# Linear attention as one interleaved loop of 64x64 tiles, in a four-layer network on one core

## The chip, the core and the metric

The kernel runs on one core of a Trainium2 chip. A core has five engines that work side by side and meet only at semaphores: TensorE (PE in the profile; its weight loads are PEld), VectorE (DVE), ScalarE (ACT), GpSimd (POOL) and SyncE (SP), which issues most of the DMAs. TensorE writes into PSUM, eight banks of 128 partitions by 512 float32 values; the other data lie in SBUF, 128 partitions wide. The metric is the device time of one execution in microseconds. The kernel before took 12747.61 us (median of three runs, 12746.17 to 12761.95).

## What is computed

The input is 32 images of 64 channels and 56x56 = 3136 positions. Four blocks follow one another: a quantised convolution block, a Mamba block, linear attention with a routed feed-forward, and window attention with a mixture of eight experts. The change concerns the third. Cut to what matters, for one image `x` (3136 tokens of 64 channels):

```python
xa = layernorm(x)                            # over the channels
q, k, v = split(xa @ W_qkv + b_qkv)
q2 = (q - mean(q)) ** 2;  k2 = (k - mean(k)) ** 2       # means over the channels
k2 = l2_normalize(k2 / (sum(k2, channels) + 1e-7), over the positions)
q2 = l2_normalize(q2 / (sum(q2, channels) + 1e-7), over the channels)
attn = v + q2 @ (k2.T @ v) / sqrt(3136)
t1 = x + attn @ W_out + b_out
xb = layernorm(t1)
w  = xb @ wr + br                            # router weight of each token
m  = w where w is among the 1567 largest of the image, else 0
t2 = t1 + xb + m * (gelu(xb @ w1 + b1) @ w2 + b2)
```

All values are float32. The kernel takes each reciprocal root as an exponential of minus half a logarithm.

## The kernel before

Two images make a pair: their 2 x 64 channels fill the 128 partitions. A pair's 3136 positions are worked through in seven chunks of 448 columns (`NCH`, `CH`); 16 pairs give 112 chunks. Weights for both images stand in block-diagonal 128x128 matrices, so each product of the attention uses the whole array, half of it on zeros. Each engine runs its own written-out program; it waits on counting semaphores and takes its instructions strictly in order.

`linear_attention` goes through each pair in two passes, since the key-value matrix `kv` needs all positions before the first output. Pass one, per chunk: centre (`LayerNorm.centre`, L1523, a product with `I - mean`), square on ScalarE (L1528), mean of squares (L1533), logarithm and exponential for the reciprocal root (L1538, L1541), scale on VectorE (L1545), query product (L1638) with its square (L1694), key and value products (L1610) with bias add (L1727), square (L1681), channel sum (L1734), reciprocal and scale (L1736 to L1740), Gram product (L1619), which gives in one `pG` both the key norms and the key-value matrix, and the query's norm: fourth power on GpSimd (L1788), mean (L1649), logarithm and exponential (L1701, L1704), product on GpSimd (L1790). Then the key norms scale the matrix (L1761 to L1769). Pass two, per chunk: query product with `kv` and value product into one bank (L1656, L1657), copy with bias (L1713), output product (L1662), residual (L1774), the same normalisation again on the residual, skip sum `t1 + xb` on GpSimd (L1793) and router product (L1674, copied at L1720). The engines' waits at the head of each pair let pass one of the next pair begin only when pass two of this pair is drained. SyncE loads whole pairs two ahead and stores `xb`, `t1 + xb` and the router's row per pair.

`route_tokens` (one block on VectorE) picks the tokens from the stored router rows. `routed_ffn` loads `xb` and `t1 + xb` per pair and runs two products a chunk (L1927 on 64x128 tiles, L1935 on 128x64 tiles) with a gelu between them (L1959), a weighting on VectorE (L1972) and a sum on GpSimd (L1983). `prepare_tokens` makes the constants ahead of all this. The expert stage, later, already centres on 64x64 tiles (L2306, L2314): `rows(img)` and `rows(half)` pick one of four quarters of the array, with the two images as rows and two halves of the chunk's columns as bands of the output, and the bank chosen by the operand's rows.

Of the kernel before, what the change touches and what calls it, by code (L numbers as in the profile page):

```python
# [29 lines left out]
P = 128  # L30
# [1433 lines left out]
def prepare_tokens(nc, S):  # L1464

    st, pe_s = S.sem("tok_step"), S.sem("tok_pe")
    S.consts = S.sb("consts", [P, 2], F32)
    S.eps, S.tiny = S.consts[:, 0:1], S.consts[:, 1:2]
    S.identb = S.sb("identb", [P, P], BF16)
    S.bkv_rep = S.sb("bkv_rep", [GT, 2, 4 * C], F32)  # L1470
    with nc.psum_tensor("tok_ps", [P, 512], F32) as ps, nc.Block() as block:
        @block.tensor
        def _(pe):
            pe.matmul(ps[0:GT, 0:4 * C], S.ones[0:1, 0:GT], S.bkv[:, :], start=True, stop=True).then_inc(pe_s, 1)

        @block.vector
        def _(v):
            s = Step(st)
            s.on(v.memset(S.eps, LN_EPS))
            s.on(v.tensor_copy(S.identb[:, :], S.ident[:, :]))  # L1480
            s.on(v.memset(S.tiny, TINY))
            v.wait_ge(pe_s, 1)
            for h in range(2):
                s.on(v.tensor_copy(S.bkv_rep[:, h, :], ps[0:GT, 0:4 * C]))
            s.done(v)


def two_back(t, c, n=2):

    return NCH * t + max(c - n + 1, 0)  # L1490
# [57 lines left out]
def linear_attention(nc, S, x_pairs, xb_pairs, s_pairs, w_rows):  # L1548
# [6 lines left out]
    NKV = 2 * NCH  # L1555
    Q_SCALE, K_SCALE = 2.0 ** 24, 2.0 ** 40
    KV_FACTOR = math.sqrt(Q_SCALE) * math.sqrt(K_SCALE) / math.sqrt(HW)
    (q_ps, q2_r, q4_r, s4_ps, lq_r, rq_r, q2n_r, kv_ps, kvb_r, ksq_r, kdst, k2_r, gram, n2_r, ln2_r, rn_r, kvn_r, nst,
     at_ps, at_r, o_ps, t1_r, s_r, w_ps, w_r, zr) = (S.count(f"la_{x}") for x in (
         "q_raw", "q2", "q4", "q4_sum", "q4_log", "q_rnorm", "q2n", "kv_raw", "kv_bias", "k_sq", "k_step", "k2", "gram",  # L1560
         "k_norm2", "k_log", "k_rnorm", "kv_normed", "k_nstep", "attn_raw", "attn", "out_raw", "t1", "s", "w_raw", "w", "zero"))
    loaded, stored = S.counts("la_loaded", 2), S.counts("la_stored", 2)
    with ExitStack() as ctx:
        def sb(name, shape, dt=F32):
            return ctx.enter_context(nc.sbuf_tensor(f"la_{name}", shape, dt))

        x, xb, t1 = (sb(n, [P, 2, HW]) for n in ("x", "xb", "t1"))
        xa, q2n = (sb(n, [P, HW]) for n in ("xa", "q2n"))
        q2, q4, rq, at = (sb(n, [P, 2, CH]) for n in ("q2", "q4", "rq", "at"))
        lq = sb("lq", [P, CH])  # L1570
        kvt, ksq, ks = sb("kvt", [GT, 2, 4, P]), sb("ksq", [GT, 2, 4, C]), sb("ks", [GT, 2, 4])
        diag, n2, kvn = sb("diag", [P, C]), sb("n2", [P, 4]), sb("kvn", [P, P])
        pX, pS, pK = ([ctx.enter_context(nc.psum_tensor(f"la_{n}{i}", [P, 512], F32)) for i in range(2)]
                      for n in ("pX", "pS", "pK"))
        pQ, pG = (ctx.enter_context(nc.psum_tensor(f"la_{n}", [P, 512], F32)) for n in ("pQ", "pG"))
        na, nb = LayerNorm(S, sb, "la_na", pX, pS[0]), LayerNorm(S, sb, "la_nb", pK, pS[0])

        def cols(c):
            return slice(CH * c, CH * c + CH)

        def kv_before(t, c, j):

            return NKV * t + max(2 * c + j - 1, 0)

        start_counts(nc, S)
        block = ctx.enter_context(nc.Block())

        @block.sync
        def _(sp):
            def load(t, b):  # L1590
                sp.dma_start(x[:, b, :], S.pair(x_pairs, t)).then_inc(loaded[b], 16)

            def store(t, half, b):
                sp.wait_ge(nb.out, NCH * t + NCH + 1)
                sp.dma_start(S.pair(xb_pairs, t), xb[:, b, :]).then_inc(stored[b], 16)
                sp.wait_ge(s_r, NCH * t + NCH + 1)
                sp.dma_start(S.pair(s_pairs, t), t1[:, b, :]).then_inc(stored[b], 16)
                sp.wait_ge(w_r, NCH * t + NCH + 1)
                sp.dma_start(S.pair(w_rows, t), x[0:2, b, :]).then_inc(stored[b], 16)
                sp.wait_ge(stored[b], 48 * half + 49)  # L1600

            load_and_store(sp, S.NP, load, store)

        @block.tensor
        def _(pe):
            def kv(t, c, j):
                pe.wait_ge(kvb_r, kv_before(t, c, j) + 1)
                for i in range(2):
                    o = CH * c + GT * (2 * j + i)
                    mm = pe.matmul(pK[j][0:GT, 4 * C * i:4 * C * i + 4 * C], xa[:, o:o + GT], S.wkv[:, :], start=True, stop=True)  # L1610
                mm.then_inc(kv_ps, 1)

            def grams(t, c):
                for j in range(2):
                    pe.wait_ge(k2_r, NKV * t + 2 * c + j + 2)
                    for i in range(4):
                        first, last = c == 0 and j == 0 and i < 2, c == NCH - 1 and j == 1 and i >= 2
                        r = slice(C * (i % 2), C * (i % 2) + C)
                        mm = pe.matmul(pG[r, 0:P], kvt[:, j, i, 0:C], kvt[:, j, i, :], start=first, stop=last)  # L1619
                    mm.then_inc(gram, 1)  # L1620
# [1023 lines left out]
```

## Time and profile before

| | us |
|---|---|
| median of three runs | 12747.61 |
| profiled execution | 12749.1 |
| its span | 12747.2 |
| mean granted clock of TensorE | 0.937 of full |
| linear attention, from its first load's issue to the router's load | 1596.4 |
| routing | 203.7 |
| routed feed-forward, products only | 401.6 |

The page of the profile gives the busy time of the engines over the whole span (TensorE 81%, VectorE 72%, ScalarE 59%, GpSimd 57%) and in 40 slices of 319 us; the linear attention lies in slices 23 to 28. Its chain of work that ended last reaches back only into the last two stages, so this stage has to be read from the views by stage, by line, by waits and by time. In the timeline the duration of a group of matmuls ends with a modelled end that overlaps the next group: from start to start is the time that a group costs when the engine is full. "xN" counts instructions; a float32 product makes two.

### The profile page before, as it was taken

What the parts mean: (1) busy time and instruction counts of PE and PEld (TensorE: products, weight loads), DVE (VectorE), ACT (ScalarE), POOL (GpSimd) and SP (SyncE); (2) the same over time, 40 slices, a digit from 0 to 9 for tenths busy, and PEclk for the clock granted to TensorE, in tenths of its full rate; (3) what the DMA queues carried; (4) which work ended last, traced back from release to release, by engine and by line L of the source; (5) the groups of instructions that cost most, each with busy time, mean ns of one, the idle gap of its engine ahead of it and who ended that gap; (6) DMA issues with size and microseconds to landing.
All of it is one profiled execution on the core that took longest, in us unless ns stands there. A gap on an engine that the chain in (4) does not pass through costs nothing. (4 is left out here: it accounts for less than half of the span.)

```text
span 12747.2 us, 141965 instructions
## 1 busy us (share of the span) xinstructions
PE 10305.9 (81%) x38876; PEld 4240.4 (33%) x38876; DVE 9214.0 (72%) x12854; ACT 7488.6 (59%) x13124; POOL 7244.4 (57%) x6458
## 2 busy tenths in 40 slices
PE   2635888888888888888888888882888877888888
PEld 1312333333333333333333344441344542222222
DVE  7977999999999999999999544446134434444444
ACT  1366666676666666666676444441555555555555
POOL 2305888888888888888888422220222223444445
PEclk9868999999999999999999999996998888999999
DMA  3345555555555455454554111110721114544554
GB/s 140 126 172 173 177 173 174 169 170 174 172 170 173 167 177 170 168 172 172 173 176 168 70 60 46 46 46 22 251 104 51 41 51 96 126 116 115 124 118 115
DMA packets 259274, 1691.75 MB, mean 133 GB/s; under 512 B 38129, under 2 KB 59774, under 8 KB 203134
## 3 DMA queue, kind: packets, MB, share of 16 engines
q1 hardware_dynamic: 254132, 1681.85, 41.1%
q8 instruction: 322, 5.28, 0.2%
q14 instruction: 426, 3.49, 0.1%
q10 hardware_dynamic: 4394, 1.13, 0.0%
HBM read 1440.40 MB, written 216.76 MB: 130 GB/s over the span
## 5 line engine op out<-in xcount | busy, mean ns | idle before, releaser
L1446 POOL TENSOR_TENSOR mb_hC<-mb_state,mb_C 128x448 f32<-128x448 f32 x3584 | 4024.0, 1136 | 813.1 <-DVE mb_state L1267 789.1
L1374 PE MATMUL mb_pY<-mb_hC,ident 128*128 128x448 f32 x7168 | 3266.7, 542 | 0.8 <-POOL mb_hC L1446 0.8
L1267 DVE TENSOR_TENSOR_SCAN mb_state<-mb_dA,mb_state,mb_pB 128x448 f32<-128x448 f32 x2688 | 3037.9, 1135 | 1.0
L1150 ACT ACTIVATE mb_dA<-mb_delta,Aneg 128x448 f32<-128x448 f32 x3136 | 1970.6, 657 | 464.3 <-DVE mb_delta L1242 409.6
L1251 DVE TENSOR_TENSOR mb_pB<-mb_pB,mb_du 128x448 f32<-128x448 f32 x3136 | 1914.3, 610 | 8.7 <-PE mb_pB L1365 7.5
L2521 POOL TENSOR_TENSOR me_t<-me_t,me_y 128x448 f32<-128x448 f32 x896 | 1050.0, 1172 | 1218.3 <-DVE me_y L2510 1218.3
L1365 PE MATMUL mb_pB<-mb_bc,sel_bc 96*128 96x448 bf16 x3136 | 1113.2, 355 | 630.4 <-DVE mb_state L1267 626.4
L2411 ACT ACTIVATE me_hid<-me_pH,moe_b 128x448 f32<-128x448 f32 x1792 | 1034.1, 631 | 912.4 <-PE me_pH L2357 912.0
L1374 PEld LDWEIGHTS mb_pY<-mb_hC,ident 128*128 128x128 f32 x7168 | 1371.0, 191 | 382.1 <-issue 264.2
L2510 DVE SCALAR_TENSOR_TENSOR me_y<-me_pY,moe_b,me_cwide 128x448 f32<-128x448 f32 x896 | 611.6, 683 | 1134.1 <-PE me_pY L2366 1117.6
L2366 PE MATMUL me_pY<-me_hid,moe_w 128*64 128x448 f32 x3584 | 892.2, 576 | 212.3 <-ACT me_hid L2411 149.1
L1365 PEld LDWEIGHTS mb_pB<-mb_bc,sel_bc 96*128 96x128 bf16 x3136 | 300.9, 96 | 2277.3 <-issue 2136.9
L2357 PE MATMUL me_pH<-me_x,moe_w_centred 64*128 64x448 f32 x3584 | 932.9, 599 | 0.0
L2175 POOL TENSOR_TENSOR wa_e<-wa_e,band 128x288 f32<-128x288 f32 x352 | 296.2, 863 | 829.5 <-ACT wa_e L2113 829.5
L1144 ACT ACTIVATE mb_pB<-mb_delta,Aneg 128x448 f32<-128x448 f32 x448 | 282.9, 631 | 647.2 <-DVE mb_state L1267 647.0
L1116 ACT ACTIVATE mb_bc<-mb_pJ 96x448 bf16<-96x448 f32 x672 | 358.4, 533 | 426.7 <-PE mb_pJ L1348 398.9
L1437 POOL TENSOR_TENSOR mb_own_dBu<-mb_du,mb_B 128x448 f32<-128x448 f32 x448 | 507.8, 1133 | 2.3 <-DMA mb_B<-mamba_c 2.3
L2357 PEld LDWEIGHTS me_pH<-me_x,moe_w_centred 64*128 64x128 f32 x3584 | 276.4, 188 | 643.9 <-ACT me_hid L2411 578.4
L1267 DVE TENSOR_TENSOR_SCAN mb_state<-mb_dA,mb_pB 128x448 f32<-128x448 f32 x448 | 479.1, 1075 | 0.0
L1793 POOL TENSOR_TENSOR la_t<-la_t,la_xb 128x448 f32<-128x448 f32 x112 | 126.6, 1131 | 556.5 <-DVE la_xb L1545 556.5
L1267 DVE TENSOR_TENSOR_SCAN mb_state<-mb_pB,mb_state,mb_own_dBu 128x448 f32<-128x448 f32 x384 | 437.5, 1139 | 0.0
L1790 POOL TENSOR_TENSOR la_q2n<-la_q,la_rq 128x448 f32<-128x448 f32 x112 | 138.9, 1240 | 520.2 <-ACT la_rq L1704 520.2
(473 smaller groups left out, 17043.0 us busy)
## 6 DMA issues: line engine op xcount, KB each, us to landing
mb_C<-mamba_c SPq DMA_DIRECT2D x896, 896.0 KB, 4.5
me_cwide<-expert_weights SPq DMA_DIRECT2D x224, 896.0 KB, 10.3
mb_B<-mamba_c SPq DMA_DIRECT2D x224, 448.0 KB, 3.7
xe_x<-in_x_dram SPq DMA_DIRECT2D x16, 1568.0 KB, 6.5
dw_x<-in_x_dram SPq DMA_DIRECT2D x16, 1568.0 KB, 9.1
h_conv<-dw_h SPq DMA_DIRECT2D x16, 1568.0 KB, 6.1
hs_h<-h_conv SPq DMA_DIRECT2D x16, 1568.0 KB, 8.1
h_pointwise<-pw_h SPq DMA_DIRECT2D x16, 1568.0 KB, 5.1
```

The costliest lines, as they stand in the source:

```text
L1150: a.activation(dA[:, k % NDA, :], delta[:, g % 2, :], ACT.Exp, scale=S.Aneg[:, n:n + 1]).then_inc(exp_r, 1)
L1251: v.tensor_tensor(wide, wide, du[:, g % 2, :], ALU.mult).then_inc(dbu_r, 1)
L1267: v.tensor_tensor_scan(h[:, n, :], *terms, h[:, n, CH - 1:CH] if g % NCH > 0 else 0.0, ALU.mult, ALU.add)\
L1365: pe.matmul(pB[J % NDB][:, 0:CH], S.sel_bc[:, n - sum(m < n for m in OWN), :], bc[:, g % 2, :], start=True, stop=True).then_inc(b_r, 1)
L1374: pe.matmul(pY[:, 0:CH], S.ident[:, :], prod[:, J % NPR, :], start=False, stop=(n == N_ST - 1)).then_inc(y_r, 1)
L1437: g_eng.tensor_tensor(own[:, k % NOWN, :], du[:, g % 2, :], bs[:, k % len(OWN), :], ALU.mult)\
L1446: g_eng.tensor_tensor(prod[:, J % NPR, :], h[:, n, :], cs[:, n, :], ALU.mult).then_inc(prod_r, 1)
L2357: mm = pe.matmul(pH[s % 2][img][:, 0:CH], S.mw1c[rows(img), e, :], xd[rows(img), t % 2, cols(c)], start=True, stop=True)
L2366: mm = pe.matmul(pY[rows(img), 0:CH], S.mw2[:, e, :], hid[:, s % 2, img, :], start=True, stop=True)
L2411: a.activation(hid[:, s % 2, img, :], pH[s % 2][img][:, 0:CH], ACT.Gelu, bias=S.moe_b1[:, e:e + 1])\
L2510: v.scalar_tensor_tensor(y[:, s % 2, :], pY[:, 0:CH], S.mb2[:, e:e + 1], cwide[:, g % 2, e, :], ALU.add, ALU.mult).then_inc(y_r, 1)
L2521: g.tensor_tensor(t3[:, t % 2, cols(c)], t3[:, t % 2, cols(c)], y[:, s % 2, :], ALU.add).then_inc(acc_r, 1)
```

## The change

The two passes become one loop over `STEPS` = 126 steps. At step s the engines work on chunk s (centre), s-1 (query, key, value), s-2 (Gram) and, ten chunks behind (`D` = 10), on the output of chunk s-10, the residual's normalisation of chunk s-11 and the router of chunk s-13. The normalisations of chunk s and s-11 share one PSUM tile `pN`, one square, one mean product, one logarithm and one exponential. All attention products except the value-output product, the Gram, the key-value selection and the query norm's mean use 64x64 tiles or tiles of 64 rows. The scaled but uncentred `x` is kept (`xs`); centring is folded into the weights (`wq_c`, `wkv_c`, `wvo_c`, `wr_c`, `w1_c`). The value and output weights become one matrix, so the copy with bias (L1713) and the product at L1662 go. The residual `t1` and the scaled `x1` are stored per chunk; the skip sum moves to `routed_ffn`, which centres `x1` again with one full product a chunk and adds it on VectorE. Loads come per chunk. `prepare_tokens` makes the folded weights with seven products. Within step s each engine keeps this order. TensorE: as in the loop below. ScalarE: logarithm and exponential of the query norm (`lq`, `rq`, chunk s-3), once in seven steps the two small ones of the key norm (`n2`), the merged square (`sq`), the router's copy (`wsb`, s-13), the merged logarithm and exponential (`lg`, `rs`), the squares of query and key (`q2`, `ksq`, s-1), once in seven the copy `kvo`. VectorE: sum, add and reciprocal of the key's channels (`ks`, s-2), once in seven `kvn`, the scaled residual `x1` (s-12), the residual `t1` (s-10), two bias adds (`kvt`, s-1), once in seven the key norm. GpSimd: `xs` (s-1), the key's scaling (s-2), the query's (s-3) and its fourth power `q4` (s-2). SyncE: the load of chunk s+4, then, each behind a wait, the stores of `t1` (s-11) and `x1` (s-13).

The semaphores of this stage count from zero instead of from one, so it calls `start_counts` no more.

```diff
 def prepare_tokens(nc, S):
...
+            pe.transpose(ps[0][:, 0:P], S.wv[:, :], S.ident[:, :]).then_inc(pe_s, 1)
+            pe.wait_ge(st, 3)
+            pe.matmul(ps[1][:, 0:P], wvt[:, :], S.woutb[:, :], start=True, stop=True).then_inc(pe_s, 1)
+            pe.matmul(ps[2][:, 0:1], S.woutb[:, :], S.bqv[:, 1:2], start=True, stop=True).then_inc(pe_s, 1)
+            pe.matmul(ps[3][0:1, 0:P], S.bqv[:, 1:2], S.woutb[:, :], start=True, stop=True).then_inc(pe_s, 1)
...
+            pe.wait_ge(st, 18)
+            pe.matmul(ps[5][:, 0:3 * P + 2], S.cent_m[:, :], raw[:, :], start=True, stop=True).then_inc(pe_s, 1)
+            pe.matmul(ps[0][0:GT, :], S.ones[0:1, 0:GT], brow[:, :, :].rearrange("p a b -> p (a b)"), start=True,
+                      stop=True).then_inc(pe_s, 1)
...
+def linear_attention(nc, S, x_pairs, xs_pairs, t1_pairs, w_rows):
...
+            def centre(s):
+                after(pe, log_r, s)
+                a, b = s < G, s - D - 1 >= 0
+                g1 = s - D - 1
+                if a:
+                    pe.wait_ge(x_in[s % XR], 16 * (s // XR + 1))
+                if b:
+                    pe.wait_ge(t1_r, g1 + 1)
+                for src, o in ([(x[:, s % XR, :], 0)] if a else []) + ([(t1[:, g1 % R1, :], HALF)] if b else []):
+                    for half in range(2):
+                        for img in range(2):
+                            mm = pe.matmul(pN[rows(half), img, o:o + HALF], S.cent_m[rows(img), rows(img)],
+                                           src[rows(img), HALF * half:HALF * half + HALF], start=True, stop=True)
+                mm.then_inc(centred, 1)
+            def mean(s):
+                pe.wait_ge(sq_r, s + 1)
+                for img in range(2):
+                    for half in range(2):
+                        mm = pe.matmul(pN[rows(img), half, span(s)], S.mean_m[rows(half), rows(half)],
+                                       sq[rows(half), img, span(s)], start=True, stop=True)
+                mm.then_inc(var_ps, 1)
+            def project(g):
...
+                for half in range(2):
+                    for img in range(2):
+                        mm = pe.matmul(pQ[rows(half), img, 0:HALF], S.wq_c[rows(img), rows(img)],
+                                       xs[rows(img), g % R, HALF * half:HALF * half + HALF], start=True, stop=True)
+                mm.then_inc(q_ps, 1)
+                after(pe, kvb_r, 2 * g)
+                for n in range(NGC):
+                    for img in range(2):
+                        mm = pe.matmul(pK[0:GT, img, P * n:P * n + P], xs[rows(img), g % R, GT * n:GT * n + GT],
+                                       S.wkv_c[rows(img), :], start=True, stop=True)
+                mm.then_inc(k_ps, 1)
...
+            def out(g):
+                pe.wait_ge(kvo_r, g // NCH + 1)
+                pe.wait_ge(q2n_r, g + 1)
+                pe.wait_ge(q2_r, min(g + D - 1, G))
+                for half in range(2):
+                    pe.matmul(pQ[:, half, 0:HALF], S.wvo_c, xs[:, g % R, HALF * half:HALF * half + HALF], start=True, stop=False)
+                for img in range(2):
+                    for half in range(2):
+                        mm = pe.matmul(pQ[rows(img), half, 0:HALF], kvo[rows(half), (g // NCH) % 2, rows(img)],
+                                       q2[rows(half), g % R, HALF * img:HALF * img + HALF], start=False, stop=True)
+                mm.then_inc(o_ps, 1)
+
+            def router(g):
...
+                for j in range(4):
+                    mm = pe.matmul(pS[32 * j:32 * j + 32, 0:GT], S.wr_c[:, :], x1[:, g % R1, GT * j:GT * j + GT], start=True,
+                                   stop=True)
+                mm.then_inc(w_ps, 1)
...
+            for s in range(STEPS):
+                if s <= G + D:
+                    centre(s)
+                if 0 <= s - D < G:
+                    out(s - D)
+                if 0 <= s - D - 3 < G:
+                    router(s - D - 3)
+                if s <= G + D:
+                    mean(s)
+                if 0 <= s - 1 < G:
+                    project(s - 1)
+                if 0 <= s - 2 < G:
+                    grams(s - 2)
+                t, c = divmod(s - 9, NCH)
+                if c == 0 and 0 <= t < S.NP:
+                    pe.wait_ge(kvn_r, 2 * (t + 1))
+                    after(pe, w_r, s - D - 3 + 1)
+                    pe.wait_ge(lq_r, min(s - 2, G))
+                    pe.matmul(pS[:, 0:P], S.halves_m[:, :], kvn[:, :], start=True, stop=True).then_inc(sel_ps, 1)
+                g = s - 2
+                if 0 <= g < G:
+                    pe.wait_ge(q4_r, g + 1)
+                    after(pe, lq_r, g)
+                    after(pe, w_r, s - D - 3 + 1)
+                    if c == 0 and t >= 0:
+                        pe.wait_ge(kvo_r, t + 1)
+                    pe.matmul(pS[:, 0:CH], S.mean_m[:, :], q4[:, g % 2, :], start=True, stop=True).then_inc(s4_ps, 1)
...
         @block.scalar
...
+                if c == 0 and 0 <= t < S.NP:
+                    a.wait_ge(sel_ps, t + 1)
+                    a.activation(kvo[:, t % 2, :], pS[:, 0:P], ACT.Identity).then_inc(kvo_r, 1)
...
         @block.vector
...
+                g = s - D - 2
+                if 0 <= g < G:
+                    after(v, x1_out[g % R1], 16 * (g // R1))
+                    after(v, w_ps, g - R1 + 1)
+                    v.wait_ge(rstd_r, s)
+                    v.tensor_tensor(x1[:, g % R1, :].rearrange("p (h n) -> p h n", h=2),
+                                    t1[:, g % R1, :].rearrange("p (h n) -> p h n", h=2), rs[:, (s - 1) % 2, :, HALF:CH],
+                                    ALU.mult).then_inc(x1_r, 1)
...
 def routed_ffn(nc, S, xs_pairs, t1_pairs, m_rows, t2_pairs):
...
+            def centre(t, b, c):
+                pe.wait_ge(s_r, two_back(t, c) + 1)
+                pe.matmul(pC[c % 2][:, 0:CH], S.cent_m[:, :], xb[:, b, cols(c)], start=True, stop=True).then_inc(c_ps, 1)
...
+                            centre(t, b, i)
...
+                        v.wait_ge(c_ps, g + 2)
+                        v.tensor_tensor(s[:, b, cols(c)], pC[c % 2][:, 0:CH], s[:, b, cols(c)], ALU.add).then_inc(s_r, 1)
...
+                        g.wait_ge(s_r, NCH * t + c + 2)
```

## Rows read from the trace of the kernel before

**Rows 1.** By stage: length, busy time of each engine (instructions), clock, DMA share, GB/s.
```profile
7126.90:8723.30 1596.40, 1326.12 (x4928) 645.22 (x4928) 732.45 (x1537) 782.63 (x1489) 366.08 (x336) 0.94 0.12 49
...
8948.60:9350.20 401.60, 378.92 (x1786) 130.78 (x1784) 76.57 (x112) 248.00 (x449) 126.88 (x112) 1.00 0.72 236
```

**Rows 2.** Timeline, TensorE, both passes: start, duration, line, operation, tiles, shape, count.
```profile
7343.55 1.09 PE L1619 MATMUL la_pG<-la_kvt 112*64 112x128 f32 x16
7344.57 1.02 PE L1649 MATMUL la_pS<-la_q,mean_m 128*128 128x448 f32 x2
7345.43 0.92 PE L1523 MATMUL la_pX<-la_x,cent_m 128*128 128x448 f32 x2
...
7352.67 0.92 PE L1523 MATMUL la_pX<-la_x,cent_m 128*128 128x448 f32 x2
...
7407.50 0.92 PE L1523 MATMUL la_pK<-la_t,cent_m 128*128 128x448 f32 x2
...
7411.55 0.92 PE L1662 MATMUL la_pQ<-la_at,wout_blk 128*128 128x448 f32 x2
7412.30 0.92 PE L1523 MATMUL la_pK<-la_t,cent_m 128*128 128x448 f32 x2
```

**Rows 3.** Waits of the stage: waiting engine and line, releaser, total us, times, longest.
```profile
DVE la_xb L1545 <- ACT la_la_nb_rstd L1541: 260.8, 112, 3.3
...
PEld la_pQ L1638 <- DVE la_xa L1545: 196.4, 112, 2.5
```

**Rows 4.** Timeline of TensorE in the expert stage, columns as in rows 2.
```profile
11300.31 0.61 PE L2306 MATMUL me_pN<-me_t,cent_m 64*64 64x224 f32 x8 [0.43 <-DVE me_rstd L2482]
11300.85 0.97 PE L2366 MATMUL me_pY<-me_hid,moe_w 128*64 128x448 f32 x4
11301.75 1.02 PE L2357 MATMUL me_pH<-me_x,moe_w_centred 64*128 64x448 f32 x4
11302.70 0.61 PE L2314 MATMUL me_pN<-me_sq,mean_m 64*64 64x224 f32 x8
```

**Rows 5.** ScalarE by line: busy us, mean ns; last, a line's min/median/max ns.
```profile
L1538 ACT ACTIVATE la_la_nb_log<-la_pS,consts 128x448 f32<-128x448 f32 x112 | 71.1, 634 | 20.3 <-PE la_pS L1533 20.3
...
L1541 ACT ACTIVATE la_la_nb_rstd<-la_la_nb_log 128x448 f32<-128x448 f32 x112 | 64.5, 576 | 10.6 <-ACT la_la_nb_log L1538 0.4
...
L1528 ACT ACTIVATE la_la_nb_sq<-la_pK 128x448 f32<-128x448 f32 x112 | 60.9, 544 | 116.1 <-PE la_pK L1523 116.1
...
L2400 ACT ACTIVATE me_rstd<-me_rstd x16: 2816/2816/2817, 10534.4 to 12561.3; 128x3136 f32<-128x3136 f32 x16
```

**Rows 6.** VectorE by line and shape: busy us, mean ns, idle before.
```profile
L1727 DVE TENSOR_TENSOR la_kvt<-la_pK,bkv_rep 112x512 f32<-112x512 f32 x224 | 147.3, 688 | 126.3 <-PE la_pG L1619 64.6 <-PE la_pK L1610 60.5
...
L1734 DVE TENSOR_REDUCE la_ks<-la_ksq 112x4 f32<-112x256 f32 x224 | 91.8, 410 | 0.0
```

**Rows 7.** Timeline, GpSimd beside VectorE; last, one VectorE line's min/median/max ns.
```profile
7341.10 1.16 POOL L1790 TENSOR_TENSOR la_q2n<-la_q,la_rq 128x448 f32<-128x448 f32 x1 [3.22 <-ACT la_rq L1704]
...
7341.63 0.65 DVE L1736 TENSOR_SCALAR la_ks<-la_ks 112x4 f32<-112x4 f32 x1
...
L2486 DVE TENSOR_TENSOR me_x<-me_t,me_rstd x112: 606/620/1567, 10537.2 to 12574.6; 128x448 f32<-128x448 f32 x112
```

**Rows 8.** Timeline of the weight preparation and the stage's first product.
```profile
7121.11 1.16 PE L1474 MATMUL tok_ps<-bkv,ones 1*112 1x256 f32 x2 [7.35 <-PEq L2530]
...
7122.31 0.76 DVE L1484 COPY bkv_rep<-tok_ps 112x256 f32<-112x256 f32 x2 [0.93 <-PE tok_ps L1474]
...
7133.98 1.86 PE L1523 MATMUL la_pX<-la_x,cent_m 128*128 128x448 f32 x2 [11.71 <-DMA la_x<-x_mamba]
```

**Rows 9.** Timeline of TensorE in the routed feed-forward, columns as in rows 2.
```profile
9103.44 1.77 PE L1927 MATMUL ff_pH<-ff_xb,ffn_w 64*128 64x448 f32 x8
...
9106.80 1.77 PE L1927 MATMUL ff_pH<-ff_xb,ffn_w 64*128 64x448 f32 x8
```

**Rows 10.** Timeline of TensorE at the start of the expert stage, after idle time.
```profile
10506.96 1.03 PE L2306 MATMUL me_pN<-me_t,cent_m 64*64 64x224 f32 x8 [8.47 <-DMA me_t<-t_attn]
```

More of the change, by code:

```diff
@@ L1602, in _, with load, store_w @@
-            load_and_store(sp, S.NP, load, store)
+            def load(g):
+                after(sp, t1_r, g - XR + 1)
+                sp.dma_start(x[:, g % XR, :], S.pair(x_pairs, g // NCH)[:, CH * (g % NCH):CH * (g % NCH) + CH])\
+                    .then_inc(x_in[g % XR], 16)
+            def store_w(t):
+                sp.wait_ge(w_r, NCH * (t + 1))
+                dst = w_rows[bass.ds(t, 1), :, :].rearrange("a i (c j n) -> (a i) c j n", j=4, n=GT)
+                for j in range(4):
+                    sp.dma_start(dst[:, :, j, :], wsb[32 * j:32 * j + 2, t % 2, :, :]).then_inc(w_out[t % 2], 16)
@@ new lines, in _ @@
+            for g in range(4):
+                load(g)
+            for s in range(STEPS):
+                if s + 4 < G:
+                    load(s + 4)
+                g = s - D - 1
+                if 0 <= g < G:
+                    sp.wait_ge(t1_r, g + 1)
+                    sp.dma_start(S.pair(t1_pairs, g // NCH)[:, CH * (g % NCH):CH * (g % NCH) + CH], t1[:, g % R1, :])\
+                        .then_inc(t1_out[g % R1], 16)
+                g = s - D - 3
+                if 0 <= g < G:
+                    sp.wait_ge(x1_r, g + 1)
+                    sp.dma_start(S.pair(xs_pairs, g // NCH)[:, CH * (g % NCH):CH * (g % NCH) + CH], x1[:, g % R1, :])\
+                        .then_inc(x1_out[g % R1], 16)
+                    if g % NCH == 0 and g > 0:
+                        store_w(g // NCH - 1)
@@ L1604, in _ @@
+            store_w(S.NP - 1)
+            for i in range(R1):
+                sp.wait_ge(t1_out[i], 16 * ((G - 1 - i) // R1 + 1))
+                sp.wait_ge(x1_out[i], 16 * ((G - 1 - i) // R1 + 1))
+            for i in range(2):
+                sp.wait_ge(w_out[i], 64 * (S.NP // 2))
         @block.tensor
         def _(pe):
[L1606 to L1611, printed above, removed]
@@ new lines, in grams @@
+            def grams(g):
+                pe.wait_ge(k2_r, g + 1)
+                if g % NCH == 0:
+                    after(pe, kvn_r, 2 * (g // NCH))
+                for n in range(NGC):
+                    for img in range(2):
+                        k = NGC * img + n
+                        mm = pe.matmul(pG[rows(img), 0:P], kvt[:, g % 2, k, 0:C], kvt[:, g % 2, k, :],
+                                       start=(g % NCH == 0 and n == 0), stop=(g % NCH == NCH - 1 and n == NGC - 1))
+                mm.then_inc(gram, 1)
```

410 lines of the change are left out of this document (200 added, 210 removed).

## Prediction

> **What bounds the kernel now.** I read three views in this order. First the busy time by stage: the linear attention runs from the issue of its first load to the issue of the router's load, 1596.4 us, 12.5% of the span. No engine is full: TensorE 1326 us, ScalarE 783, VectorE 732, GpSimd 366; its granted clock is 0.94 of full [rows 1]. The routed feed-forward, the other stage that changes, has TensorE busy 379 of 402 us at full clock: it is TensorE-bound. Then the timeline of TensorE inside an image pair. The first pass issues one centring product (L1523) every 7352.67 - 7345.43 = 7.24 us, the second every 7412.30 - 7407.50 = 4.80 us [rows 2]. Per chunk that is 12.04 us, 1348 us for 112 chunks; the other 248 us lie at the 16 turns between passes and pairs, where the pipelines drain. Then the waits of the stage: TensorE's query product waits 196 us for VectorE's normalised chunk, and VectorE 261 us for ScalarE's reciprocal root [rows 3]. The passes are rings of hand-overs in which TensorE holds the largest share, and drains lie between them.
>
> **The new step, on TensorE.** The change makes one loop of 126 steps (112 chunks, ten apart, and the tail), and each of the 102 full steps does one chunk of each pass. I price its TensorE work from start to start of neighbouring groups, so that a change of tile shape is inside each price. Eight instructions on 64x64 tiles with 224 columns take 0.54 us (L2306 to L2366); four of 64x128 with 448 columns 0.95, four of 128x64 0.90 [rows 4]. Sixteen of 112x64 with 128 columns take 1.02 us (L1619 to L1649), two full ones of 448 columns 0.86 with the change of shape (L1649 to L1523) and 0.75 without one (L1662 to L1523) [rows 2].
> - centre, 16 instructions on 64x64 tiles (both passes): twice 0.54, less one change of shape: 1.0
> - out: four full ones of 224 columns (the 896 columns of the 0.86) and eight on 64x64 tiles (0.54): 1.35
> - router, eight on 128x32 tiles with 112 columns: no row; above nothing, below the 0.54 of twice the columns; I take 0.45
> - mean, eight on 64x64 tiles with 448 columns, four at a time: as the 0.95
> - query 0.54; key and value, 16 on 64x112 tiles with 128 columns, as the 1.02; Gram 1.02; the query-norm mean 0.86.
>
> Sum 7.19, so **7.2 us a step**. The centring of the next chunk, the output product and the router fill TensorE while ScalarE works; before, each pass waited alone.
>
> Here a rule speaks against the change. The rows show four 64x64 tiles at work together (eight instructions of 224 columns in 0.54 us, where one after another, at the 0.75/4 = 0.19 us that 224 columns take in a full product, they would need 1.5), and some 0.15 to 0.2 us lost at each change of shape: 0.95 and 0.90 for what two at a time would stream in 0.75 [rows 2, 4]. The Trainium skill, page "TensorEngine Tiling (Array Packing)", section "Key Properties", says that a change of tiling mode drains the engine. The step has seven such changes; by rule and row alike 7 x 0.2 = 1.4 us of it are drains, and they are already in the sum.
>
> **The other engines in a step.** ScalarE: 544 ns for a square of 448, 634 for a logarithm, 576 for an exponential, and (2816 - 576)/2688 = 0.83 ns for each further element [rows 5]. The merged normalisations work on 896 elements at once: square 0.92, logarithm 1.01, exponential 0.95; with the query's logarithm 0.63, exponential 0.58 and square 0.63, the key's square of 512 (0.60) and the router's 112 (0.35) that is 5.7 us. VectorE: two bias adds of 0.69, the residual much the same, its reduction at most 0.82 (twice 0.41), scaling 0.62, small steps 0.6: 4.1 us [rows 6, 7]. GpSimd: four products of at most 1.16 x 512/448 = 1.33: under 5.3 [rows 7]. So TensorE is the bound. Two rings must close inside a step. From the query-norm mean over the query's logarithm, exponential and the square (0.63 + 0.58 + 0.92, with 0.4 of hand-overs 2.5) to the next mean, beside 2.8 of centre, out and router: 0.3 spare. And from the key product over the bias adds (1.38), the key square (0.60), the same three (2.13) and mean, query and key products (2.51), with 0.5 of hand-overs: 7.1. So the step can hardly fall below 6.8, even with cheaper pieces.
>
> **The stage.** 102 x 7.2 = 734. The ten filling steps lack out, router and half of centre and mean, and wait for ScalarE: 0.2 + 0.63 + 0.58 + 0.54 + 0.2 + 0.54 + 1.56 + 1.02 + 0.86 = 6.1, the first two less: 55. The tail, 12 steps of 3.5 (half centre, out, router, half mean, hand-overs): 42. Once in seven chunks the key norm passes through one more chain, and the next query-norm mean waits for a copy (kvo) that stands behind the key square on ScalarE: about 1.4, with two small logarithms before the square 0.5, so 1.9; 16 x 1.9 = 30. First load, from the stage's start at 7126.9 to the first product at 7133.98: 7 [rows 1, 8]; last stores 11. The loads move into chunks, issued four steps ahead on SyncE's queue behind waits for the residual and the scaled chunk of the step before; with more than 20 us in hand against the 7 of that first load they cost nothing while the step exceeds 2 us. Sum 879, so 1596 - 879 = 717 less. The fill is paid once, where each of the 16 pairs paid its turns.
>
> **What comes back.** The routed feed-forward must now centre each chunk itself: one product on full tiles (0.75 for its columns) as one more change of shape. Its chunk takes 9106.80 - 9103.44 = 3.36 us for 16 instructions that stream two at a time in 3.0, so 0.18 a change [rows 9]: 0.93 x 112 = 104. VectorE's extra add (0.69) has 2.5 us idle beside it a chunk. At the pairs' starts TensorE waits for ScalarE, which can hide 0 to 10: I take +100, bounds 75 and 115. The weight preparation, 2 us now (7121.11 to 7123.07) [rows 8], becomes a chain of seven products, some 20 copies and eight small loads: the copies at 0.1 to 0.7, two products of 386 and 512 columns on a cold engine; +2 to +12, I take +7.
>
> The profiled run took 12749.1 (span 12747.2 and 1.9 around it), 1.5 above the median of the runs, less than the sum resolves: 12749.1 - 717 + 100 + 7 = **12140 us**.
>
> **Rivals.**
> 1. The port: VectorE's small scalar step takes 0.65 us while a GpSimd product runs (0.17 otherwise), its end falling on that product's end, and a product of two SBUF operands 0.62 at the median and 1.57 at most [rows 7]. After the change GpSimd works up to 5.3 us in a step of 7.2, before 366/112 = 3.3 in a chunk of 14, and VectorE's scaling of the residual (two SBUF operands) stands between reduction and residual. Both delays together, 0.48 + 0.95, push the residual past the point where the query product takes its bank; 0.75 of it shows: step 7.95, time 12140 + 77 = 12220. Against it: GpSimd's product starts only when VectorE's reciprocal ends, so VectorE is usually first. The Trainium skill, "GPSIMD Engine Reference", section "8. Key points", states such contention for VectorE instructions in a 2-port mode or with two SBUF inputs; the rows agree in kind.
> 2. The passes interleave in program order, not in time: some wait (the shared query bank, the shared pS) closes a ring through both. At worst a step is a filling and a tail step, 6.1 + 3.5 = 9.6: 12140 + 102 x 2.4 = 12385. Halfway it is 12260. For it: in-order engines that each take several waits a step; against: each has 0.3 us or more spare above.
> 3. Slower: the quarter tiles run one after another here. Then 8 instructions of 224 columns take 8 x 0.19 = 1.5 us, the mean twice that: centre 3.2, out 0.86 + 1.5, router 0.8, mean 3.1, query 1.5, key and value 1.9, Gram 1.02, norm 0.86: step 14.7, stage 879 + 102 x 7.5 + 40 = 1684, net 1684 - 1596 + 107, so 12945. It decides from a step of 13.2 us, (1596 - 107 - 145)/102. Against it stands the 0.54 of the expert stage, where each row of tiles writes its own bank, as all these products do in the new code.
> 4. The clock: at the start of the expert stage the same eight 64x64 instructions last 1.03 us instead of 0.61, after idle time, at half clock [rows 10]. Should TensorE not hold 2.4 GHz here, the step becomes 7.2 x 1.03/0.61 = 12.2: stage 879 + 510 + 45 = 1434, 12690 in all. Against: 1.00 granted in the feed-forward on half tiles [rows 1], and fewer gaps here than before.
>
> **Chances.** Forecast, step 6.7 to 7.6: 0.57; port 0.20; passes in series 0.16; tiles one after another 0.03; clock 0.04. The range takes in the low ends (step 6.8, feed-forward +75, preparation +2: 12070), the port and most of the series: 12060 to 12320. Runs of this kernel can tell 0.2% (25 us) from no change: faster 0.95, within 0.02 (a clock low for longer than rival 4 has it), slower 0.03.
>
> **What would show it.** In the profile after: a stage of about 880 us with TensorE over 90% busy and its clock near 1; centre products 7.2 us apart; the first matmul of mean without idle time before it; the feed-forward about 500 us; VectorE's scaling at 0.62. A step near 8 with that scaling over 1 us is the port; idle time before the query or out product is rival 2; 64x64 groups of 1.5 us are rival 3, a granted clock near 0.5 rival 4. I would be wrong if TensorE's sum isn't the bound.

## The result and the profile after

The changed kernel takes 12122.66 us (median of four runs, 12112.33 to 12132.69), the kernel before 12754.78 beside it: ratio 0.9507, 95% interval 0.9484 to 0.953. The forecast was 12140. The profiled execution took 12112.33. Of all the runs reported here one, of the version with the value product ahead of the centring, took 30926.74 us at a granted clock of 0.48; it is left out of the figures.

By stage, columns as in [rows 1]: the linear attention, then the feed-forward's products.

```profile
7123.30:7999.60 876.30, 812.35 (x9752) 469.71 (x9752) 435.10 (x865) 618.28 (x978) 499.02 (x448) 0.99 0.27 90
...
8226.00:8705.00 479.00, 479.00 (x2010) 164.74 (x2008) 136.88 (x223) 247.52 (x449) 124.89 (x111) 1.00 0.61 198
```

The linear attention fell from 1596.2 to 876.3 us (from its first load's issue to the router's load), with TensorE busy 93% of it at a granted clock of 0.99. The feed-forward, from its first load's issue to its last store's, grew from 422.7 to 503.3; the weight preparation, to the attention's first load, from 6.0 to 8.9. That is -719.9 + 80.6 + 2.9 = -636.4, all but 0.4 of the change in the profiled time (12749.1 to 12112.33).

A plain step of the loop on TensorE, in the timeline of the kernel after (columns as in [rows 2]):

```profile
7612.04 0.61 PE L1706 MATMUL la_pN<-la_x,cent_m 64*64 64x224 f32 x8
7612.47 0.56 PE L1706 MATMUL la_pN<-la_t,cent_m 64*64 64x224 f32 x8
7612.96 1.02 PE L1749 MATMUL la_pQ<-la_xs,token_w 128*128 128x224 f32 x4
7613.91 0.61 PE L1752 MATMUL la_pQ<-la_q,la_kvo 64*64 64x224 f32 x8
7614.45 0.40 PE L1762 MATMUL la_pS<-la_x,wr_centred 128*32 128x112 f32 x8
7614.78 0.98 PE L1714 MATMUL la_pN<-la_sq,mean_m 64*64 64x448 f32 x8
7615.58 0.56 PE L1723 MATMUL la_pQ<-la_xs,token_w 64*64 64x224 f32 x8
7616.07 1.13 PE L1729 MATMUL la_pK<-token_w,la_xs 64*112 64x128 f32 x16
7617.13 1.09 PE L1740 MATMUL la_pG<-la_kvt 112*64 112x128 f32 x16
7618.16 1.02 PE L1792 MATMUL la_pS<-la_q,mean_m 128*128 128x448 f32 x2
7619.11 0.61 PE L1706 MATMUL la_pN<-la_x,cent_m 64*64 64x224 f32 x8
```

No group has an idle time in brackets: the step of 7.07 us is TensorE's work end to end. One step in seven, where a pair's key norm is due, is long. All engines' timeline of one, on the lines that matter:

```profile
7596.47 1.04 POOL L1907 TENSOR_TENSOR la_kvt<-la_ksq,la_ks 112x512 f32<-112x512 f32 x1 [1.42 <-DVE la_ks L1856]
...
7597.41 1.67 DVE L1868 TENSOR_TENSOR la_x<-la_t,la_rstd 128x448 f32<-128x448 f32 x1
...
7597.47 1.13 POOL L1912 TENSOR_TENSOR la_q<-la_q,la_rq 128x448 f32<-128x448 f32 x1
...
7597.74 0.98 PE L1714 MATMUL la_pN<-la_sq,mean_m 64*64 64x448 f32 x8
...
7599.12 0.68 DVE L1875 SCALAR_TENSOR_TENSOR la_t<-la_pQ,b_out_value,la_x 128x448 f32<-128x448 f32 x1
7599.95 0.61 PE L1723 MATMUL la_pQ<-la_xs,token_w 64*64 64x224 f32 x8 [1.22 <-DVE la_t L1875]
...
7602.57 0.49 PE L1784 MATMUL la_pS<-la_kvn,halves_m 128*128 128x128 f32 x2
7604.06 0.99 PE L1792 MATMUL la_pS<-la_q,mean_m 128*128 128x448 f32 x2 [1.00 <-ACT la_kvo L1840]
...
7604.82 0.62 DVE L1868 TENSOR_TENSOR la_x<-la_t,la_rstd 128x448 f32<-128x448 f32 x1
...
7604.99 1.35 POOL L1907 TENSOR_TENSOR la_kvt<-la_ksq,la_ks 112x512 f32<-112x512 f32 x1 [2.87 <-DVE la_ks L1856]
```

This step (7595.00 to 7604.98) is 9.97 us. The query product waits 1.22 for the residual `t1`, which stands behind a scaling (L1868) that took 1.67 us instead of 0.62 beside GpSimd's products; the query-norm mean waits 1.00 for the copy `kvo`. In the plain step that follows, VectorE is first by 0.17 us, and GpSimd's product pays (1.35 instead of 1.04).

One plain step, from 7251.24, falls out of the pattern. It has no key norm and takes 8.40 us:

```profile
7252.71 1.04 POOL L1907 TENSOR_TENSOR la_kvt<-la_ksq,la_ks 112x512 f32<-112x512 f32 x1 [1.42 <-DVE la_ks L1856]
7252.90 2.42 DVE L1868 TENSOR_TENSOR la_x<-la_t,la_rstd 128x448 f32<-128x448 f32 x1 [0.27 <-issue]
...
7256.06 0.61 PE L1723 MATMUL la_pQ<-la_xs,token_w 64*64 64x224 f32 x8 [1.10 <-DVE la_t L1875]
```

VectorE, idle for 0.27 without a wait that the profile shows, came 0.19 us after GpSimd's product of the keys. Its scaling ended only after that product and the next (which ended at 7254.84), and the query product waited 1.10 for the residual.

### The profile page after: what moved, and what is told of

It reads as the page before. It is cut to its first block and busy times, and to the rows that moved or that the text cites. A ratio compares the mean times of both kernels' runs of the same rounds, so it can differ in the third digit from the quotient of the medians.

```text
span 12110.6 us, 151066 instructions
## 1 busy us (share of the span) xinstructions
PE 9901.6 (82%) x43935; PEld 4099.9 (34%) x43935; DVE 8979.5 (74%) x12311; ACT 7320.5 (60%) x12613; POOL 7375.6 (61%) x6570
## 5 line engine op out<-in xcount | busy, mean ns | idle before, releaser
L2116 POOL TENSOR_TENSOR ff_s<-ff_s,ff_y 128x448 f32<-128x448 f32 x112 | 126.7, 1132 | 618.0 <-DVE ff_y L2104 618.0
L2499 PEld LDWEIGHTS me_pY<-me_hid,moe_w 128*64 128x64 f32 x3584 | 182.3, 138 | 740.7 <-DVE me_y L2643 473.1
```

Source lines behind the costliest of these rows:

```text
L2499: mm = pe.matmul(pY[rows(img), 0:CH], S.mw2[:, e, :], hid[:, s % 2, img, :], start=True, stop=True)
```

## The experiments

Step lengths are from centre to centre on TensorE; "stage" is from the first load's issue to the router's load. Where no number of runs is given it is one run; five of the changed kernel lie between 12097.29 and 12115.29 us, so the readings go by step and stage and not by whole times. The theory: a plain step is TensorE's sum, quarter tiles and changes of shape together; the long step holds two separate waits; the feed-forward pays for its centring alone. Rivals: a ring through ScalarE sets the step, the quarter tiles bring little, the long step is one chain.

**The changed kernel again**, as the yardstick.

> The changed kernel once more, as the yardstick of this set: 12120 us within 15. Its linear attention takes 876 us, a plain step 7.06 us, and the step in which a key-value matrix is finished (once in seven, s = 7t + 9) 9.97 us, 2.9 more.

12109.12 us (five runs), ratio 0.9491 (0.9478 to 0.9504); stage 876.4, steps 7.06 and 9.97 as before.

**The copy early.** TensorE's selection product moves from behind the Gram to behind the mean, ScalarE's `kvo` from behind the key square to ahead of the query's square.

```diff
-                if 0 <= s - 1 < G:
-                    project(s - 1)
-                if 0 <= s - 2 < G:
-                    grams(s - 2)
...
                     pe.matmul(pS[:, 0:P], S.halves_m[:, :], kvn[:, :], start=True, stop=True).then_inc(sel_ps, 1)
+                if 0 <= s - 1 < G:
+                    project(s - 1)
+                if 0 <= s - 2 < G:
+                    grams(s - 2)
```

> Only the selection product moved behind the mean and its copy (kvo) ahead of the query square on ScalarE. Theory of two waits: the query-norm mean waits no more for the copy (1.46 us) and the product (0.3) falls into the idle time before the query product: long step 8.2, stage 850 us. Rival (port): another wait takes its place, long step above 9.2.

12098.88 us; long step 8.52 (8.2 expected), stage 855.1. The wait for `kvo` is gone, that for the residual stays (10.7 us in 13 waits).

**The residual first.** In long steps VectorE adds `t1` before it scales `x1`.

```diff
-                g = s - D - 2
-                if 0 <= g < G:
+                def scaled(g):
...
+                if c and 0 <= s - D - 2 < G:
+                    scaled(s - D - 2)
                 g = s - D
...
+                if not c and 0 <= s - D - 2 < G:
+                    scaled(s - D - 2)
```

> The other half of the pair of edits alone: in the long step (once in seven) VectorE adds the residual to its chunk before it scales the next one; TensorE's and ScalarE's order stay. Two separate waits (my theory): the 1.22 us in which the query product waits for that residual go, the 1.0 us in which the query-norm mean waits for the copy kvo stay: long step 9.97 - 1.22 = 8.75 us, stage 876 - 15 x 1.22 = 858, about 18 us less time in all. Rival, one chain (the late residual makes the key norm and so the copy late, so that mending it mends both): long step under 8 us, 30 us or more. Second rival, the scaling delays the key product's bias adds instead: no gain, long step 9.5 or more. Plain steps 7.06 in each.

12091.22 us; long step 8.52 (8.75 expected), stage 856.1; only the wait for `kvo` is left (13.0 us in 13). Mending one wait, then, does not mend the other. Each edit took 1.45, more than its wait. For the copy that is the wait of 1.00 and the selection product's group beside it. For the residual, mean to query product is 2.21 from start to start in the long step and 0.80 in the plain one, 1.41 more, of which the view marks 1.22 as idle.

**Both edits.**

> Both orders changed: key-value selection and its copy early, and in that step the residual ahead of the scaled chunk on VectorE. Theory (two waits of in-order engines, 1.46 us for the copy with 0.3 for the product, 1.2 for the residual, make up the 2.9 us): the long step falls from 9.97 to 7.1 to 7.4, the stage by about 40 us to 836, time 12080. Rival (GpSimd's port alone, which slows VectorE whatever the order): the long step stays above 9, time within 15 of the changed kernel.

12077.26 us (five runs), ratio 0.9467 (0.9454 to 0.948); stage 842.9, no wait of TensorE left, long step 7.64 (7.1 to 7.4 expected). It is 0.58 above the plain one, which the selection product costs; alone, each edit had hidden that product in the other wait, so the gains (1.45 and 1.45) do not add up to 2.33.

**The port apart.** Instead of an edit of VectorE's order, GpSimd's query scaling (L1912) waits in long steps until VectorE's scaling is done.

```diff
                     g_.wait_ge(rq_r, g + 1)
+                    if (s - 9) % NCH == 0 and 0 <= s - D - 2 < G:
+                        g_.wait_ge(x1_r, s - D - 1)
                     g_.tensor_tensor(q2[:, g % R, :], q2[:, g % R, :], rq[:, g % 2, :], ALU.mult).then_inc(q2n_r, 1)
```

> In the long step alone (once in seven) GpSimd's query scaling waits until VectorE has scaled its chunk; nothing is taken away or put in another order on VectorE. If the shared port is what stretches that scaling to 1.67 us there, it takes 0.62 again, the residual comes in time for the query product, and the long step falls from 9.97 to the 8.52 that changing VectorE's order gave, 20 us less time. Rival, the scaling is long for another reason (it follows the key norm, or it reads a late operand): 1.67 and 9.97 stay. Second rival, the wait delays GpSimd's next products and so the query-norm mean: long step above 9.97.

12095.94 us; long step 8.94, stage 862.0. The timeline of such a step, and VectorE's scaling in the view by line (min/median/max ns):

```profile
7582.83 0.63 DVE L1868 TENSOR_TENSOR la_x<-la_t,la_rstd 128x448 f32<-128x448 f32 x1
...
7583.61 1.13 POOL L1914 TENSOR_TENSOR la_q<-la_q,la_rq 128x448 f32<-128x448 f32 x1 [0.67 <-DVE la_x L1868]
...
7584.32 0.61 PE L1723 MATMUL la_pQ<-la_xs,token_w 64*64 64x224 f32 x8 [0.18 <-DVE la_t L1875]
```
```profile
L1868 DVE TENSOR_TENSOR la_x<-la_t,la_rstd x82: 611/615/627, 7252.6 to 7845.8; 128x448 f32<-128x448 f32 x82
```

With GpSimd's query scaling held back, VectorE's takes 0.63 in the long steps too, and the long step loses 9.97 - 8.94 = 1.03, the stretch (1.67 - 0.63) but for 0.01. So it is GpSimd's product that stretches VectorE's. The expected step of 8.52 was too low, as the residual still comes after the scaling (0.18 of wait left). The odd plain step, before the stretch of this view, is not held back: the scaling takes 2.42 there again and the step 8.39.

**The 64x64 products first.** On top of both edits, the output's products with `kvo` come ahead of the full value product, right behind the centring: one change of shape fewer.

```diff
-                for half in range(2):
-                    pe.matmul(pQ[:, half, 0:HALF], S.wvo_c, xs[:, g % R, HALF * half:HALF * half + HALF], start=True, stop=False)
...
-                                       q2[rows(half), g % R, HALF * img:HALF * img + HALF], start=False, stop=True)
...
+                                       q2[rows(half), g % R, HALF * img:HALF * img + HALF], start=True, stop=False)
+                for half in range(2):
+                    mm = pe.matmul(pQ[:, half, 0:HALF], S.wvo_c, xs[:, g % R, HALF * half:HALF * half + HALF], start=False, stop=True)
```

> As both orders changed, and the output's quarter tiles go ahead of its full product, behind the centring's quarter tiles, so that one change of tile shape a step goes. Theory (TensorE's sum with 0.15 to 0.2 us for each change sets the step): plain step 6.87 to 6.92 instead of 7.06, another 15 to 20 us off, time 12062. Rival (the ring over ScalarE and VectorE, worked out as 7.1, sets it): step stays at 7.06, time as with both orders.

12055.66 us (five runs), ratio 0.9456 (0.9443 to 0.9469), the fastest version here; stage 825.7, plain step 6.90, no wait on TensorE. One change of shape is 0.16 us here.

**Value product ahead of the centring** (`out_value`), on top of both edits: behind the query-norm mean, full tiles after full tiles, so two changes fewer.

```diff
+                if 0 <= s - D < G:
+                    out_value(s - D)
                 if s <= G + D:
                     centre(s)
                 if 0 <= s - D < G:
                     out(s - D)
```

> On top of both repairs of the long step: the value product of the output (full tiles) goes ahead of the centring, right behind the query-norm mean (full tiles too), and the output's 64x64 products follow the centring's. Against the changed kernel two of eight changes of shape fall away, where putting the 64x64 products first took away one and gave 0.16 us a step. If a change of shape costs 0.15 to 0.2 us wherever it is: plain step 6.70 to 6.75, about 14 us below the 12055.66 of that version, 12042. Rival, the ring that left the step at 6.60 without the value product closes earlier now, as the centring comes 0.8 us later: the step stays at 6.9 or grows.

12067.03 us (median of five runs), ratio 0.947 (0.9458 to 0.9482): no gain clear of the noise over both edits alone; stage 845.9 instead of 842.9. Plain step 7.17. The timeline of TensorE:

```profile
7606.98 0.61 PE L1706 MATMUL la_pN<-la_x,cent_m 64*64 64x224 f32 x8
...
7608.28 0.40 PE L1765 MATMUL la_pS<-la_x,wr_centred 128*32 128x112 f32 x8
7609.07 0.98 PE L1714 MATMUL la_pN<-la_sq,mean_m 64*64 64x448 f32 x8 [0.39 <-ACT la_sq L1819]
```

Without the wait of 0.39 TensorE's groups come to 6.78, 0.28 under 7.06 for the two changes of shape. But the rival's step came: the later centring makes the square late (ScalarE idles 0.45 before it, for the centring), and the ring centre, square, mean and on to the value product closes at 7.17.

**No value product**, to see how far below TensorE's sum the rings lie.

```diff
-                for half in range(2):
-                    pe.matmul(pQ[:, half, 0:HALF], S.wvo_c, xs[:, g % R, HALF * half:HALF * half + HALF], start=True, stop=False)
```

> The output product leaves out its value part (two full products of 224 columns and the change of shape after them), so the output lacks that part. If TensorE's sum sets the step, the 0.95 us of that group go: plain step 6.1 us, time about 100 us less. If the ring of the prediction (key product, bias adds, key square, logarithm, exponential, square, mean, query product) sets it, the step falls to 6.8 and no further, some 28 us less. Between the two the ring exists and is shorter than I worked out.

12080.78 us; plain step 6.60. The timelines of TensorE and of ScalarE:

```profile
7606.46 1.13 PE L1729 MATMUL la_pK<-token_w,la_xs 64*112 64x128 f32 x16
...
7611.78 0.98 PE L1714 MATMUL la_pN<-la_sq,mean_m 64*64 64x448 f32 x8 [0.58 <-ACT la_sq L1812]
...
7613.07 1.13 PE L1729 MATMUL la_pK<-token_w,la_xs 64*112 64x128 f32 x16
```
```profile
7609.10 0.63 ACT L1835 ACTIVATE la_ksq<-la_kvt 112x512 f32<-112x512 f32 x1 [0.30 <-DVE la_kvt L1881]
7609.63 0.62 ACT L1799 ACTIVATE la_lq<-la_pS,consts 128x448 f32<-128x448 f32 x1
7610.34 0.58 ACT L1802 ACTIVATE la_rq<-la_lq 128x448 f32<-128x448 f32 x1
7610.82 0.90 ACT L1812 ACTIVATE la_sq<-la_pN 128x896 f32<-128x896 f32 x1
```

The third case: TensorE has 0.58 idle before the mean, so its sum is 6.02 here, and the ring of the prediction, key product, bias adds, key square, then three operations without idle, mean, query, key product, takes 6.60.

**The query product twice.**

```diff
-                for half in range(2):
-                    for img in range(2):
...
+                for again in range(2):
+                    for half in range(2):
+                        for img in range(2):
...
```

> The query product is issued twice, four more products on 64x64 tiles with 224 columns and no further change of shape; all else as in the changed kernel. If TensorE sets the step with quarter tiles four at a time, four such products are half of the 0.54 us of the eight in the expert stage, or at most the 0.49 of the query group: plain step 7.06 + 0.27 to 0.49 = 7.33 to 7.55 us, time 30 to 55 us more. If TensorE has slack in a step: 7.06 and no difference. If quarter tiles ran one after another, 4 x 0.19: 7.8 us, 80 us more.

12147.32 us; plain step 7.44, stage 918.9. Four more products on 64x64 tiles cost 0.38, between the ends: TensorE has no slack, and the quarters work at once.

**Full tiles** for centring and mean.

```diff
-                            mm = pe.matmul(pN[rows(half), img, o:o + HALF], S.cent_m[rows(img), rows(img)],
...
+                    mm = pe.matmul(pN[:, k, 0:CH], S.cent_m[:, :], src, start=True, stop=True)
...
-                        mm = pe.matmul(pN[rows(img), half, span(s)], S.mean_m[rows(half), rows(half)],
...
+                    mm = pe.matmul(pN[:, k, 0:CH], S.mean_m[:, :], sq[:, k, :], start=True, stop=True)
```

> Centring and mean of the merged normalisations go back to full tiles of 128x128 (two products of 448 columns each in place of 16 and 8 products on 64x64 tiles); the layout of their bank follows, the rest stays. By columns at the 0.75 us that 448 take on full tiles, centre goes from 0.92 to 1.5 us and mean from 0.80 to 1.5, less two changes of shape that fall away (norm mean to centre, centre to out; 0.1 to 0.2 each): plain step 7.06 + 1.28 - 0.3 = 8.05 us, stage about 875 + 100, time near 12220. Rival 1, a change of shape costs so much that the quarter tiles bring little: step 7.4 or less, time 12150 or less. Rival 2, the step is set by the ring through ScalarE, and TensorE has slack: 7.06.

12236.68 us; plain step 8.40, stage 1002.9. The timeline of TensorE:

```profile
7647.55 0.91 PE L1704 MATMUL la_pN<-la_x,cent_m 128*128 128x448 f32 x2
7648.30 0.92 PE L1704 MATMUL la_pN<-la_t,cent_m 128*128 128x448 f32 x2
7649.05 0.92 PE L1744 MATMUL la_pQ<-la_xs,token_w 128*128 128x224 f32 x4
...
7650.77 1.77 PE L1710 MATMUL la_pN<-la_sq,mean_m 128*128 128x448 f32 x4
7652.47 0.61 PE L1718 MATMUL la_pQ<-la_xs,token_w 64*64 64x224 f32 x8
```

Centre 1.50 (0.92 on quarters), mean 1.70 (0.80): the quarter tiles are worth 1.34 us a step here. The expectation let two changes of shape fall away, but full tiles bring a new one between mean and query product. By groups the 0.35 between 8.05 and 8.40 closes. Mean and query come to 0.25 more than the 1.50 of the columns and the 0.49 of the query group before: the new change. The two that fell away gave 0.10 each (value product and query-norm mean 0.85, before 0.95), not 0.15. So a change of shape has no one price here: 0.10 to 0.25 us by place.

The long step stayed, though. One of this run, from its first group to the next step's:

```profile
7595.57 0.92 PE L1704 MATMUL la_pN<-la_x,cent_m 128*128 128x448 f32 x2
...
7604.71 0.99 PE L1787 MATMUL la_pS<-la_q,mean_m 128*128 128x448 f32 x2 [0.99 <-ACT la_kvo L1835]
7605.54 0.92 PE L1704 MATMUL la_pN<-la_x,cent_m 128*128 128x448 f32 x2
```

It is 9.97 as before, with the plain step 1.34 longer; only the wait for `kvo` is left (12.0 us in 12). It is 9.97 as well without the value product, where the plain step fell to 6.60 (three others, of 11.0 to 12.8, lie where the granted clock fell, in one to 0.50, that is 1.2 GHz, after steps in which TensorE idled 0.58). With the query product twice it is 10.35, longer by the same 0.38 as the plain step. So the long step is not TensorE's sum with two waits added: it is a path of its own. By the timeline it runs from the query-norm mean over ScalarE's query norm and key norm, VectorE's key norm, scaling and residual, the query and key products, the bias adds, the key square and `kvo` to the next query-norm mean. Centre, out, router and mean are not on it; each edit shortened it, until TensorE's sum of 7.64 took over.

**The feed-forward without its centring.**

```diff
-                            centre(t, b, i)
...
-                        v.wait_ge(c_ps, g + 2)
-                        v.tensor_tensor(s[:, b, cols(c)], pC[c % 2][:, 0:CH], s[:, b, cols(c)], ALU.add).then_inc(s_r, 1)
```

> The routed feed-forward leaves out its centring product and the add that puts it into the skip, so its output lacks the centring; linear attention stays as in the changed kernel. Whether the centring alone is what the stage lost: then the steady chunk goes back from 4.31 us to 3.36 and the stage from 503 to 423 us, 80 less. Rival, by the chunk's price alone as the prediction had it, 112 x 0.95 = 106: the stage falls to 397. Second rival, part of the 80 comes from elsewhere (loads, the folded weights): it stays above 435.

12032.9 us; from the first load's issue to the last store's 424.4, 79 less, the chunk 3.36. Steady chunk of the kernel after in the timeline of TensorE, then the waits of the experiment's TensorE between the stage's ends (releaser, total us, times, longest):

```profile
8437.72 1.77 PE L2052 MATMUL ff_pH<-ff_xb,ffn_w_centred 64*128 64x448 f32 x8
8439.42 1.02 PE L2057 MATMUL ff_pC<-ff_xb,cent_m 128*128 128x448 f32 x2
8440.37 1.72 PE L2064 MATMUL ff_pY<-ff_hid,ffn_w 128*64 128x448 f32 x8
8442.03 1.77 PE L2052 MATMUL ff_pH<-ff_xb,ffn_w_centred 64*128 64x448 f32 x8
```
```profile
PE ff_pH L2052 <- DMA ff_m<-router_m: 10.7, 11, 2.1
PE ff_pH L2052 <- ACT ff_hid L2088: 9.2, 16, 1.1
```

The chunk of 4.31 costs 0.95 more than the 3.36 of [rows 9], 106 in all. But TensorE waited 19.9 us at the turns of the pairs for the mask's load and the gelu, as before the change (10.3 and 8.5); in the changed kernel both waits are gone, hidden by the longer chunks. 106 - 20 = 86, 7 more than what was measured. From pair to pair the sum comes closer: seven chunks take 30.0 us in the changed kernel and 24.3 in the experiment where the mask is there in time; 16 x 5.7 = 91, less the mask's 10.7, is 80.

## Why the prediction was right, and which terms missed

- **The bound.** TensorE's sum sets the step, as forecast: no wait in a plain step but one, 0.38 more for four products more, 0.16 less for one change of shape less. By pieces (forecast in brackets): centre 0.92 (1.0), out 1.49 (1.35), router 0.33 (0.45), mean 0.80 (0.95), query 0.49 (0.54), key and value 1.06 (1.02), Gram 1.03 (1.02), query-norm mean 0.95 (0.86): 7.07 against 7.19. The largest misses nearly cancel: the mean was 0.15 too dear, out 0.14 too cheap. Out's value product alone took 0.95, with a change of shape on either side, where the 0.86 of [rows 2] held one. In the 14 long steps the sum is not the bound; the forecast had them as the sum and a wait.
- **Changes of shape.** I counted seven in a step; there are eight, at 0.16 where one was taken out, 1.3 us against the 1.4 forecast (an estimate, as the price went from 0.10 to 0.25 by place). The Trainium skill, "TensorEngine Tiling (Array Packing)", section "Key Properties", has it that a change of mode drains the engine. The 0.16 agrees.
- **The floor.** "The step can hardly fall below 6.8" was 0.2 too high: without the value product the ring closed at 6.60. It lay 0.3 under the best version and decided in no version with the value product.
- **The long step** was the worst miss inside the stage: +2.91 where the prediction had +1.9. It added a wait for `kvo` to TensorE's sum, where a path through ScalarE and VectorE sets the whole step, and it did not see that the port (rival 1) would strike just there: with the key norm ahead of it VectorE starts its scaling while GpSimd already works. Rival 1's counter-argument, VectorE is usually first, held in plain steps (0.62 at the median) but one, where VectorE came 0.19 late and the step took 8.40. 14 long steps of 2.91 are 41, not 30. VectorE's residual add, which has one input in PSUM, stayed at 0.67 to 0.69 throughout. The Trainium skill, "GPSIMD Engine Reference", section "8. Key points", states this contention for VectorE instructions with two SBUF inputs. The trace agrees.
- **The stage** came to 876.3 against 879 by luck in part, because misses cancel: plain steps 102 x 7.06 = 720 (734), long steps 41 (30), first load 2.5 (7), filling 60 with one long step in it (55), tail 43 (42), last stores 9 (11); the rest, 1 us, is single steps off the pattern.
- **The feed-forward**, +100 forecast, +80.6 measured: the step that failed is the price of the turns. The prediction let 0 to 10 us of ScalarE's waits hide; 18.8 did, since the mask's load was waited for too. The chunk's 0.93 measured 0.95. Its 19 are most of the 28 by which 12140 lies above the profiled time.
- **The other rivals.** Passes in series: no wait binds in a plain step but that one. Tiles one after another: a centre of 0.92, not 3.2. The clock: 0.99 granted in the stage.

**The preparation**: +7 forecast, +2.9 measured to the attention's first load. The stage's first load in the kernel before; then the timeline of the kernel after, the preparation's first and last work, the first loads and the stage's first product:

```profile
7127.08 0.81 SPq L1591 DMA_DIRECT2D la_x<-x_mamba  x2
```
```profile
7114.47 0.45 PE L1495 MATMUL tok_ps<-ident,wv_blk 128*128 128x128 f32 x1 [7.34 <-PEq L2663]
...
7122.14 0.69 DVE L1539 COPY bkv_rep<-tok_ps 112x512 f32<-112x512 f32 x1 [1.35 <-PE tok_ps L1503]
...
7123.31 3.68 SPq L1660 DMA_DIRECT2D la_x<-x_mamba  x8
...
7125.85 1.03 PE L1706 MATMUL la_pN<-la_x,cent_m 64*64 64x224 f32 x8 [3.75 <-DMA la_x<-x_mamba]
```

Between the ends that the forecast took, first product and last copy, the preparation grew from 2.0 us to 8.4 (7114.47 to 7122.83): +6.4, close to the +7. What the sum lacked is the gap behind it, 4.0 us before (7123.07 to 7127.08) and 0.5 after (7122.83 to 7123.31): -3.5. The new stage does without `start_counts`, whose block stood in that gap; that this is the reason is not tested. The first product starts 2.5 us after the load's issue (7123.31), where a whole pair's load took the 7 of [rows 8].

## What to carry to other kernels

When two dependent passes each leave TensorE idle, run them as one loop some chunks apart and price the step by TensorE's groups from start to start; then look at the rare step: it can be a path of its own, which work on TensorE's groups leaves as it is, and each part cut from it counts only until TensorE's sum takes over. Order the groups so that equal tile shapes stand together, but only while the product that feeds the longest ring stays early. And before a product is moved into a later stage, look for that stage's own waits: they pay part of it.

## What the runs showed of the hardware that I had not expected

In these rows the engine that is second pays for the shared port, and VectorE can pay for more than one product: its product of two SBUF operands took 2.42 us instead of 0.62 where GpSimd had begun 0.19 earlier and had a second product behind. It took 1.67 where it began in the last 0.10 of the first, and 0.63 where it began so and the second was held back. GpSimd's product took 1.35 instead of 1.04 where VectorE was first by 0.17. A wait of GpSimd on VectorE, which adds work to nobody, gave 1.03 us back in each long step.
